# A graph layer's edge batches, spread differently over the passes beside them, and its denominators by one product

## The chip, the cores and the metric

The kernel is one program on one core of a Trainium2 chip. The metric is the device time in microseconds, from start to end of one execution. A core has five engines that run side by side and wait for one another by semaphores: TensorE (PE, with PEld for its weight loads), VectorE (DVE), ScalarE (ACT), GpSimd (POOL) and SyncE (SP), the last of which here only issues DMAs.

## What is computed

For 3125 nodes of 256 features, 50000 edges sorted by destination:

```python
xn = _layernorm(x, axis=-1)
x = x + gnn(xn, edges) + mix(xn)        # graph attention with 4 heads; mixing with 8 heads
x = x + ffn(_layernorm(x, axis=-1))     # 8 experts, 2 per token

# gnn: h = xn @ W; per edge e = exp(leaky_relu(a_src[src] + a_dst[dst]) - m[dst])
msg = alpha[:, :, None] * h[src]
out = jax.ops.segment_sum(msg, dst, num_segments=N)

# mix, per head of 32 features: a quadratic form of the query over sums of the keys
y = A * einsum(qn, qn, kv_mod) + scale**2 * einsum(qn, kv) + scale**4 * vsum
y_norm, y = (y[..., :1], y[..., 1:])
y = y / y_norm
```

`y_norm` is the denominator: one number per node and head, by which the 32 results of the head are divided.

## The kernel before

Nodes lie in 25 tiles of 128. Between the projections at the start and the experts at the end stands one long stretch in which two jobs run interleaved: the mixing, in two passes over the nodes, and the messages of the edges.

**The edges** are cut into 110 batches (`NBT`) of four slots with 128 edges each. For a batch, POOL gathers the source rows from DRAM with four indirect DMAs into one of 8 buffers (`gather`, L874). It does so in one loop over all batches; ahead of batch b it waits until batch b - 8 is summed. DVE builds a one-hot of the destinations (`edge_batches`, L1910). ACT scales the rows by the edge weights, head by head (`scaled_messages`, L1010): 16 operations for a batch below `early`; from `early` on DVE scales two of the four slots in one operation (L1918) and ACT does the other 8. PE multiplies one-hot and rows (`aggregate`, L1308) into two banks of PSUM, and DVE adds each bank to its node tile (`accumulate`, L1900). PE sums batch b - 1 where its order has batch b, and DVE adds b - 2 there.

**The mixing.** The first pass (steps 0 to 28 of a loop that each engine has in its own order) projects, normalizes and expands keys, and sums products of keys with values on PE (L1337 to L1344); DVE makes the products of pairs (`pairs`, L1891) and the normalized vectors (L1852 to L1882), ACT squares, copies and norms. Steps 29 to 32 turn the sums into coefficients. The second pass has 14 groups (a block of 512 nodes, the last of 128, times two halves of the features), each with four steps (`c` = 0 to 3), 56 in all and one at the end. In each step PE makes sums of pairs of a query's features (`pair_sums`, L1511), ACT squares them (L1124), and PE multiplies the squares of the step before by the coefficients (`use`, L1523, L1528, L1530). One bank of PSUM, number 5, takes in turn, one per step: `gram_products` (L1479), from which DVE makes `tq` (L2080); `half_shifts` (L1485); `denominators` (L1491): four small products of `tq` with four columns of `blocks`, which DVE completes, inverts and copies out over 32 columns each (L2094 to L2096); and `spread` (L1500): four transposes of that, which ACT copies to `rbc` (L1135). With `rbc` DVE makes the quotients (L2088) at the next step 0. In steps 2 and 3 PE also projects a finished node tile (`mix_out`, L1469, in bank 5 too), which DVE adds (L2100). `blocks` is 128 by 128, with ones in four blocks of 32 on the diagonal.

**The order.** The function `edges(step)` says which batches stand in a step; all engines use it. Before, a step from 8 to 32 has two (`ER`), so `early` is 50, and the second pass takes the other 60 as 17 per 16 steps (`EN`, `ED`). The first of a step's batches stands ahead of the rest of the step's mixing on ACT, DVE and PE, the others later in it.

Of the kernel before, what the change touches and what calls it, by code (L numbers as in the profile page):

```python
# [10 lines left out]
ALU = mybir.AluOpType  # L11
ACT = mybir.ActivationFunctionType
# [4 lines left out]
P = 128  # L17
N = 3125
# [3 lines left out]
MH, MD = 8, 32  # L22
# [4 lines left out]
KD = D // P  # L27
# [3 lines left out]
QC = P // MD  # L31
# [14 lines left out]
NBT = NS // SB  # L46
NBUF, OB = 8, 3
KA = 2
EN, ED = 17, 16
ER = 2  # L50
assert NS % SB == 0 and NG * GE == EPAD
ACOL = D + 2 * GH
PAD_DST = 4096
# [71 lines left out]
def gps_layer(nc, x, src, dst, wcat, wgt, att_src, att_dst, gbias, bqkv, wpt, bproj, temp,  # L125
# [3 lines left out]
    def sb(name, shape, dt=F32):  # L129
        return ctx.enter_context(nc.sbuf_tensor(name, shape, dt))  # L130

    def sem(name):
        return ctx.enter_context(nc.semaphore(name))
# [12 lines left out]
    with ctx:  # L146
# [26 lines left out]
        identf = sb("identf", [P, P])  # L173
        onesf = sb("onesf", [P, P])
        lower = sb("lower", [P, P])
        blocks = sb("blocks", [P, P])
# [62 lines left out]
        tq, rbc = ([view(A, o + (2 * q + u) * BW, BW) for u in range(2)] for q in range(2))  # L239
# [17 lines left out]
        sv = [sb(f"sv{g}", [P, 1]) for g in range(KD)]  # L257
        pairf = sb("pairf", [P, NQC, P])
        pair16 = sb("pair16", [P, P])


        gb = [view(A, RG0 + u * SB * TE * ACOL, SB * TE * ACOL, "p (k c) -> p k c", c=ACOL) for u in range(NBUF)]
# [26 lines left out]
        rt = view(A, G20 + 356, 16)  # L289
# [100 lines left out]
        S_EDGE = S_BULK + 1  # L390
        S_A = S_T + 4
        S_END = S_A + ZR + 1
        early = ER * (S_A - S_EDGE)

        T_KP = 5
        KW = MD + SQ
# [9 lines left out]
        def edges(step):  # L406

            def due(s):
                if s < S_EDGE:
                    return 0  # L410
                if s < S_A:
                    return ER * (s - S_EDGE)
                return min(NBT, early + (s - S_A) * EN // ED)
            return range(due(step), NBT if step == S_END - 1 else due(step + 1))

        def mixed(r, slot):

            n = max(0, 2 * (r - KD) + slot)
            return min(n, NT)

        def width(b):
            return min(BW, NP - b * BW)
# [125 lines left out]
        s_z16 = sem("half_shift_sums")  # L548
        s_z16s = sem("half_shift_squares")
        s_dn = sem("denominators_summed")  # L550
        s_den = sem("denominators_read")


        s_ksq = sem("key_squares")
# [4 lines left out]
        s_bias = sem("biases_added")  # L559
        s_side = sem("side_products")  # L560
        s_sided = sem("side_products_read")
        s_rb = sem("inverses_spread")
        s_rbc = sem("inverses_in_sbuf")


        o = 0
# [90 lines left out]
        def over(v, n):  # L657

            return ap(v, 0, [list(q) for q in v.ap] + [[0, n]])
# [270 lines left out]
        def _(act):  # L930
# [186 lines left out]
            def squares_of_sums(n):  # L1117
                r, c = n // NQC, n % NQC
                w = width(r // KD)
                for half in range(2):  # L1120
                    act.wait_ge(s_z, 2 * n + half + 1)
                    if n >= 2 and not half:
                        act.wait_ge(s_zu, n - 1)
                    A_.activation(zsq[n % 2][:, 2 * half:2 * half + 2, 0:w], ps[:, 2 * half:2 * half + 2, 0:w], ACT.Square)\  # L1124
                      .then_inc(s_zs, 1)
                if c == 1:
                    act.wait_ge(s_z16, r + 1)
                    if r:
                        act.wait_ge(s_y, r)
                    A_.activation(z16[:, 0:w], ps[:, 5, 0:w], ACT.Square).then_inc(s_z16s, 1)  # L1130
                if c == 3:
                    act.wait_ge(s_rb, r + 1)
                    if r >= 2:
                        act.wait_ge(s_yT, r - 1)
                    A_.copy(rbc[r % 2][:, 0:w], ps[:, 5, 0:w]).then_inc(s_rbc, 1)  # L1135
            for n in range(ZR + 1):
                if n < ZR:
                    squares_of_sums(n)
# [47 lines left out]
        def _(pe):  # L1186
# [300 lines left out]
            def denominators(r):  # L1487
                w = width(r // KD)
                pe.wait_ge(s_z16s, r + 1)
                for j in range(w // P):  # L1490
                    last = MM(ps[:, 5, j * QC:(j + 1) * QC], tq[r % 2][:, j * P:(j + 1) * P], blocks[:, 0:P:MD],  # L1491
                              start=True, stop=True)
                last.then_inc(s_dn, 1)

            def spread(r):
                w = width(r // KD)
                pe.wait_ge(s_den, r + 1)
                pe.wait_ge(s_mor, mixed(r, 1))
                for j in range(w // P):
                    last = TR(ps[:, 5, j * P:(j + 1) * P], tq[r % 2][:, j * P:(j + 1) * P], identf[:, :])  # L1500
                last.then_inc(s_rb, 1)

            def pair_sums(n):
                r, c = n // NQC, n % NQC
# [27 lines left out]
            for n in range(ZR + 1):  # L1532
                r, c = n // NQC, n % NQC
                if n < ZR:
                    pair_sums(n)
                if n:
                    use(n - 1)
                if n < ZR:
                    (gram_products, half_shifts, denominators, spread)[c](r)
                edge_sums(edges(S_A + n))  # L1540
                if n < ZR and c >= 2 and r >= KD:
                    if c == 2:
                        pe.wait_ge(s_den, r + 1)
                    else:
                        pe.wait_ge(s_rbc, r + 1)
                    mix_out(mixed(r, c - 2))
            aggregate(NBT - 1)
            for m in range(mixed(RQ, 0), NT):
# [76 lines left out]
        def _(dve):  # L1625
# [13 lines left out]
            V.memset(ssmin[:, 0:MH], (EPS_N / QSCALE) ** 2)  # L1639
            V.memset(ssmin[:, MH:2 * MH], EPS_N ** 2)  # L1640
            V.memset(cnt, 0.0)
            V.memset(offs, 0.0)
            st(V.memset(blocks[:, :], 0.0))
            for h in range(QC):
# [429 lines left out]
            def gram_terms(r):  # L2074
                b, g = r // KD, r % KD
                w = width(b)
                dve.wait_ge(s_t, r + 1)
                if r >= 2:
                    dve.wait_ge(s_rb, r - 1)
                V.scalar_tensor_tensor(tq[r % 2][:, 0:w], ps[:, 5, 0:w], sk[g][:, 0:1], qT[:, g, b * BW:b * BW + w],  # L2080
                                       ALU.add, ALU.mult).then_inc(s_tq, 1)

            def quotients(r):
                b, g = r // KD, r % KD
                w = width(b)
                dve.wait_ge(s_y, r + 1)
                dve.wait_ge(s_rbc, r + 1)
                V.scalar_tensor_tensor(yT[b % 2][:, g, 0:w], ps[:, 4, 0:w], sv[g][:, 0:1], rbc[r % 2][:, 0:w],  # L2088
                                       ALU.add, ALU.mult).then_inc(s_yT, 1)

            def inverses(r):
                n = width(r // KD) // P * QC
                dve.wait_ge(s_dn, r + 1)
                st(V.tensor_scalar(rt[:, 0:n], ps[:, 5, 0:n], float(N), None, ALU.add))  # L2094
                st(V.reciprocal(rt[:, 0:n], rt[:, 0:n]))
                V.tensor_copy(tq[r % 2][:, 0:n * MD].rearrange("p (n c) -> p n c", c=MD), over(rt[:, 0:n], MD)).then_inc(s_den, 1)  # L2096

            def add_mixed(m):
                dve.wait_ge(s_mo, m + 1)
# [2 lines left out]
            for n in range(ZR + 1):  # L2102
                r, c = n // NQC, n % NQC
                edge_batches(edges(S_A + n))
                if c == 0 and r < RQ:
                    gram_terms(r)
                if c == 0 and r:
                    quotients(r - 1)
                if c == 2:
                    inverses(r)  # L2110
                if n < ZR and c >= 2 and r >= KD:
                    add_mixed(mixed(r, c - 2))
# [211 lines left out]
```

## Time and profile before

| | us |
|---|---|
| median of 3 runs | 1359.82 (1358.73 to 1360.74) |
| the profiled execution | 1356.39 |
| its span, first to last instruction | 1354.7 |
| PE busy | 1169.9 (86%) |
| DVE busy | 797.6 (59%) |
| POOL busy | 741.8 (55%) |
| ACT busy | 713.7 (53%) |

The stages can be told by their lines: the first pass with edges runs from 289 us (step 9) to about 459, the middle steps to 521, the second pass to 834, then come the second layer norm, the choice of experts and, from 936 us on, the experts. Times in a row are microseconds from the span's start. A timeline row is start, duration, engine, line, operation and, in brackets, the engine's idle time ahead of it with what ended it; "issue" there is time in which it waited for nothing that the profile shows. A matmul of this type counts as two instructions.

### The profile page before, as it was taken

The numbers are of one execution on the slowest core, as the hardware profiler recorded it, in microseconds if no ns is written. First come the engines' busy times: TensorE is split into PE (matmuls) and PEld (weight loads), VectorE is DVE, ScalarE is ACT, GpSimd is POOL, SyncE is SP. The second block draws the span as 40 slices with busy tenths as digits, with TensorE's granted clock in tenths as the row PEclk, the third lists the DMA queues.
The fourth block names the chain that finished last, engine by engine and source line by source line (L and its number), as shares of the span: only waits on it lengthen the run. The fifth ranks groups of instructions, "written<-read, shape, count | busy, mean of one in ns | idle before, by whom it ended". The sixth has DMA issues, their size and how long they took to land.

```text
span 1354.7 us, 25698 instructions
## 1 busy us (share of the span) xinstructions
PE 1169.9 (86%) x7992; PEld 851.8 (63%) x7993; DVE 797.6 (59%) x1680; ACT 713.7 (53%) x2419; POOL 741.8 (55%) x690
## 2 busy tenths in 40 slices
PE   5989756778888879999999995557999999999996
PEld 4655433345555555555545564457999999999995
DVE  7789779789999855445454457975323322322321
ACT  2700011599999999777777774331333333333331
POOL 5577302877777777777777775702333333333322
PEclk9989867989999879999999998558999999999998
DMA  6654664333333333333333335951212112212211
GB/s 206 224 163 151 215 217 157 92 107 102 103 103 100 99 101 101 117 102 117 115 116 101 114 113 181 388 201 32 35 35 40 31 34 37 33 33 35 34 22 13
DMA packets 69857, 146.34 MB, mean 108 GB/s; under 512 B 16040, under 2 KB 44028, under 8 KB 68604
## 3 DMA queue, kind: packets, MB, share of 16 engines
q0 software_dynamic: 34688, 74.47, 21.5%
q1 hardware_dynamic: 33292, 67.96, 14.3%
q10 hardware_dynamic: 1776, 2.65, 0.6%
q8 instruction: 53, 0.87, 0.2%
q14 instruction: 48, 0.39, 0.1%
HBM read 125.55 MB, written 20.41 MB: 108 GB/s over the span
## 4 chain that ended last, share of the span: by engine, by line
PE 56%; DVE 22%; ACT 6%; issue 6%; POOL 5%; DMA 2%; DVEq 2%; SPq 1%; POOLq 0%; ACTq 0%
PE ps L1608 15%; PE ps L1618 14%; PE ps L1308 6%; POOL arena L874 5%; ACT arena L1010 5%; DVE arena L1891 4%; PE ps L1246 4%; PE ps L1511 3%; PE ps L1523 3%; PE ps L1215 2%; DVE acc L1900 1%; DVEq L1895 1%; PE ps L1255 1%; DVE arena L1848 1%; PE ps L1469 1%
## 5 line engine op out<-in xcount | busy, mean ns | idle before, releaser
L874 POOL DMA_INDIRECT arena<-h_d,tables x440 | 455.0, 1034 | 135.2 <-issue 129.8
L1010 ACT ACTIVATE arena<-arena 128x64 f32<-128x64 f32 x1280 | 317.5, 337 | 3.2 <-DMA arena<-h_d,tables 3.2
L1308 PE MATMUL ps<-arena 128*128 128x264 f32 x880 | 226.1, 402 | 20.8 <-DVE acc L1900 11.3
L916 POOL DMA_INDIRECT out<-acc,tables x56 | 89.0, 1589 | 254.9 <-DVE acc L2283 241.3
L1608 PE MATMUL ps<-acc 128*128 128x128 f32 x1792 | 211.2, 277 | 0.0
L1608 PEld LDWEIGHTS ps<-acc 128*128 128x128 f32 x1792 | 206.7, 194 | 0.1
L1308 PEld LDWEIGHTS ps<-arena 128*128 128x128 f32 x880 | 163.5, 196 | 64.9 <-issue 33.5
L1618 PE MATMUL ps<-arena,acc 128*128 x896 | 202.5, 379 | 0.0
L1177 ACT ACTIVATE acc<-ps,b_s 128x128 f32<-128x128 f32 x448 | 128.2, 369 | 120.1 <-PE ps L1608 120.0
L1618 PEld LDWEIGHTS ps<-arena,acc 128*128 128x128 f32 x896 | 166.0, 190 | 20.3
L2271 DVE COPY acc<-arena 128x1024 f32 x112 | 80.4, 718 | 121.9 <-PE ps L1608 121.4
L1900 DVE TENSOR_TENSOR acc<-acc,ps 128x264 f32 x220 | 93.3, 424 | 76.8 <-PE ps L1308 53.7
L1124 ACT ACTIVATE arena<-ps 128x1024 f32<-128x1024 f32 (+1 forms) x112 | 98.3, 929 | 71.1 <-PE ps L1511 71.1
L2280 DVE TENSOR_TENSOR acc<-ps,arena 128x256 f32<-128x256 f32 x56 | 23.8, 425 | 160.9 <-PE ps L1618 158.1
L1168 ACT COPY acc<-ps 128x256 f32<-128x256 f32 x56 | 20.9, 373 | 170.0 <-PE ps L1597 170.0
L1337 PE MATMUL ps<-arena 128*32 128x512 f32 (+1 forms) x400 | 60.8, 681 | 32.4 <-DVE arena L1891 32.2
L1891 DVE TENSOR_TENSOR arena<-arena,ps 128x1920 f32<-128x1920 f32 x40 | 85.8, 2146 | 4.5 <-ACT ps L1045 4.5
L850 POOL DMA_INDIRECT arena<-asr_d,arena x64 | 72.1, 1127 | 29.7 <-issue 19.2
L1325 PE MATMUL ps<-arena 128*128 128x512 f32 (+1 forms) x200 | 76.8, 530 | 0.3 <-ACT arena L1057 0.3
L1910 DVE TENSOR_TENSOR arena<-iota_f,tables 128x512 f32<-128x512 f32 x110 | 75.3, 685 | 0.0
L1246 PE MATMUL ps<-arena 128*100 128x328 bf16 x384 | 65.4, 323 | 11.3 <-DVE arena L1832 8.4
L1246 PEld LDWEIGHTS ps<-arena 128*100 128x100 bf16 x384 | 48.3, 133 | 32.4 <-DVE arena L1832 14.4
(379 smaller groups left out, 1545.0 us busy)
## 6 DMA issues: line engine op xcount, KB each, us to landing
arena<-dl_d SPq DMA_DIRECT2D x22, 640.0 KB, 7.0
arena<-lo_d SPq DMA_DIRECT2D x16, 656.0 KB, 4.2
arena<-h_d,tables POOLq DMA_INDIRECT x440, 2.8
arena<-in_w SPq DMA_DIRECT2D x4, 1664.0 KB, 11.7
arena<-in_w SPq DMA_DIRECT2D x4, 1632.0 KB, 25.9
arena<-hi_d SPq DMA_DIRECT2D x16, 287.0 KB, 4.8
h_d<-arena SPq DMA_DIRECT2D x25, 128.0 KB, 4.4
xn_d<-acc SPq DMA_DIRECT2D x5, 640.0 KB, 4.4
```

The source lines that it names most:

```text
L874: pool.indirect_dma_start(gb[u][:, k, 0:D], None, h_d, bass.IndirectOffsetOnAxis(tsrc[:, j:j + 1], 0)).then_inc(s_gg[u], 16)
L916: pool.indirect_dma_start(out, bass.IndirectOffsetOnAxis(pidx[:, j:j + 1], 0), ys[j % 2], None, bounds_check=N - 1, oob_is_err=False, comp ...
L1010: ins = A_.activation(v, v, ACT.Copy, scale=wm[:, m + k, h:h + 1])
L1124: A_.activation(zsq[n % 2][:, 2 * half:2 * half + 2, 0:w], ps[:, 2 * half:2 * half + 2, 0:w], ACT.Square)\
L1177: last = A_.activation(hT[u][:, c, :], ps[:, 1 + 2 * u + n_, (c % 4) * P:(c % 4 + 1) * P], ACT.Relu, bias=b1_s[:, ds(ej * HC + c, 1)])
L1246: last = MM(ps[0:NT * GH, n % 5, 0:EF], tsp[:, s, :], lob[i // 2 % LB][:, col], start=(s == 0), stop=(s == 2))
L1308: last = MM(ps[:, 6 + s, 0:ACOL], oh[b % OB][:, m, :], gb[u][:, m, :], start=(k == 0), stop=(k == TE - 1))
L1608: last = MM(ps[:, 1 + 2 * (u % 2) + n_, c * P:(c + 1) * P], w1c[n_][:, k, c * P:(c + 1) * P], xfT[u % 2][:, k, :], start=(k == 0), stop=(k ...
L1618: last = MM(ps[:, 5 + u % 2, 0:D], hT[u % 2][:, c, :], w2_s[:, ds(e, 1), c, :].rearrange("p o n -> p (o n)"), start=(c == 0), stop=(c == H ...
L1891: V.tensor_tensor(phi[g].rearrange("p h (r i) -> p h r i", i=MD)[:, :, 1:SQ], k0, k1, ALU.mult).then_inc(s_phi, 1)
L1900: V.tensor_tensor(q, q, ps[:, 6 + s, 0:ACOL], ALU.add).then_inc(s_accd, 1)
L2271: V.tensor_copy(w1c[n_], w1_s[:, ds(e, 1), :, n_ * HH:(n_ + 1) * HH].rearrange("p o k n -> p (o k) n"))\
```

## The change

Batches move from the first pass and the middle steps to the second pass: three per two steps in steps 8 to 28, one in each of steps 29 to 32, and 75 in 56 steps of the second pass. The order of batches stays, and so does the rule for where in a step they stand. `early`, the batch from which DVE scales two slots, follows: 35.

The denominators come from one product with the whole of `blocks`, which gives each sum 32 times over, so that nothing needs spreading. ACT adds the number of nodes (`nodes`) in its copy, one step earlier; DVE inverts all columns in place, in step 3. The spread and two semaphores are gone; `tq` is free for the next but one group when the product is done.

```diff
-EN, ED = 17, 16
-ER = 2
+CN, CD = 3, 2
+EN, ED = 75, 56
...
-        early = ER * (S_A - S_EDGE)
+        early = (S_T - S_EDGE) * CN // CD + S_A - S_T
...
+                if s < S_T:
+                    return (s - S_EDGE) * CN // CD
                 if s < S_A:
-                    return ER * (s - S_EDGE)
+                    return (S_T - S_EDGE) * CN // CD + s - S_T
                 return min(NBT, early + (s - S_A) * EN // ED)
...
-                if c == 3:
-                    act.wait_ge(s_rb, r + 1)
+                if c == 2:
+                    act.wait_ge(s_dn, r + 1)
                     if r >= 2:
                         act.wait_ge(s_yT, r - 1)
-                    A_.copy(rbc[r % 2][:, 0:w], ps[:, 5, 0:w]).then_inc(s_rbc, 1)
+                    A_.activation(rbc[r % 2][:, 0:w], ps[:, 5, 0:w], ACT.Identity, bias=nodes[:, 0:1]).then_inc(s_rbc, 1)
...
             def denominators(r):
                 w = width(r // KD)
                 pe.wait_ge(s_z16s, r + 1)
-                for j in range(w // P):
-                    last = MM(ps[:, 5, j * QC:(j + 1) * QC], tq[r % 2][:, j * P:(j + 1) * P], blocks[:, 0:P:MD],
-                              start=True, stop=True)
-                last.then_inc(s_dn, 1)
-
-            def spread(r):
-                w = width(r // KD)
-                pe.wait_ge(s_den, r + 1)
-                pe.wait_ge(s_mor, mixed(r, 1))
-                for j in range(w // P):
-                    last = TR(ps[:, 5, j * P:(j + 1) * P], tq[r % 2][:, j * P:(j + 1) * P], identf[:, :])
-                last.then_inc(s_rb, 1)
+                MM(ps[:, 5, 0:w], blocks[:, :], tq[r % 2][:, 0:w], start=True, stop=True).then_inc(s_dn, 1)
...
                 if n < ZR and c >= 2 and r >= KD:
-                    if c == 2:
-                        pe.wait_ge(s_den, r + 1)
-                    else:
-                        pe.wait_ge(s_rbc, r + 1)
+                    pe.wait_ge(s_rbc, r + 1)
+                    pe.wait_ge(s_mor, mixed(r, c - 2))
                     mix_out(mixed(r, c - 2))
...
             def inverses(r):
-                n = width(r // KD) // P * QC
-                dve.wait_ge(s_dn, r + 1)
-                st(V.tensor_scalar(rt[:, 0:n], ps[:, 5, 0:n], float(N), None, ALU.add))
-                st(V.reciprocal(rt[:, 0:n], rt[:, 0:n]))
-                V.tensor_copy(tq[r % 2][:, 0:n * MD].rearrange("p (n c) -> p n c", c=MD), over(rt[:, 0:n], MD)).then_inc(s_den, 1)
+                w = width(r // KD)
+                dve.wait_ge(s_rbc, r + 1)
+                st(V.reciprocal(rbc[r % 2][:, 0:w], rbc[r % 2][:, 0:w]))
...
-                if c == 2:
+                if c == 3:
                     inverses(r)
```

## Rows read from the trace of the kernel before

**Rows 1.** Busy time by stretch: length, PE, PEld, DVE, ACT, POOL, clock, DMA, GB/s.
```profile
289.00:459.00 170.00, 145.68 (x1200) 89.14 (x1192) 157.69 (x274) 159.41 (x661) 130.40 (x131) 1.00 0.35 101
521.00:796.00 275.00, 271.40 (x1489) 143.74 (x1488) 134.30 (x281) 210.31 (x587) 211.33 (x210) 1.00 0.38 110
```

**Rows 2.** Groups by line, POOL, 420 to 826.9: busy, mean ns, idle and its releasers.
```profile
L874 POOL DMA_INDIRECT arena<-h_d,tables x308 | 312.2, 1014 | 95.0 <-issue 90.8 <-PE ps L1308 4.2
```

**Rows 3.** One line's view, L874: shortest, median and longest ns of all gathers.
```profile
L874 POOL DMA_INDIRECT arena<-h_d,tables x440: 952/957/2564, 237.0 to 825.9; - x147
```

**Rows 4.** Timeline of POOL, gathers: start, duration, idle ahead.
```profile
420.00 0.96 POOL L874 DMA_INDIRECT arena<-h_d,tables  x1 [0.30 <-issue]
...
463.29 0.96 POOL L874 DMA_INDIRECT arena<-h_d,tables  x1 [1.43 <-PE ps L1308]
...
825.89 0.96 POOL L874 DMA_INDIRECT arena<-h_d,tables  x1 [0.30 <-issue]
```

**Rows 5.** Timeline of ACT: scalings of batches 1, 34 and 109, and the first squares.
```profile
280.73 3.93 ACT L1010 ACTIVATE arena<-arena 128x64 f32<-128x64 f32 x16
...
455.50 3.93 ACT L1010 ACTIVATE arena<-arena 128x64 f32<-128x64 f32 x16
...
522.73 1.91 ACT L1124 ACTIVATE arena<-ps 128x1024 f32<-128x1024 f32 x2
...
829.49 0.82 ACT L1010 ACTIVATE arena<-arena 128x64 f32<-128x64 f32 x3 [3.15 <-DMA arena<-h_d,tables]
```

**Rows 6.** Timeline of DVE in the first pass.
```profile
285.13 2.15 DVE L1891 TENSOR_TENSOR arena<-arena,ps 128x1920 f32<-128x1920 f32 x1 [1.92 <-ACT ps L1045]
...
288.97 0.43 DVE L1900 TENSOR_TENSOR acc<-acc,ps 128x264 f32 x1 [0.88 <-issue]
...
452.34 0.42 DVE L1900 TENSOR_TENSOR acc<-acc,ps 128x264 f32 x1
...
453.62 0.24 DVE L1852 RECIPROCAL arena<-arena 128x16 f32<-128x16 f32 x1
...
458.59 0.43 DVE L1900 TENSOR_TENSOR acc<-acc,ps 128x264 f32 x1 [0.65 <-issue]
```

**Rows 7.** Timeline of DVE and POOL together, at two gather starts.
```profile
597.84 0.49 DVE L2096 COPY arena<-arena 128x512 f32<-128x512 f32 x1
597.87 0.95 POOL L874 DMA_INDIRECT arena<-h_d,tables  x1 [0.30 <-issue]
...
643.26 0.68 DVE L1918 TENSOR_TENSOR arena<-arena 128x512 f32<-128x512 f32 x1
643.34 1.44 POOL L874 DMA_INDIRECT arena<-h_d,tables  x1 [0.30 <-issue]
```

**Rows 8.** Timeline of PE in the second pass.
```profile
605.69 2.02 PE L1308 MATMUL ps<-arena 128*128 128x264 f32 x8 [1.20 <-ACT arena L1010]
...
627.89 0.66 PE L1500 MATMUL ps<-identf,arena 128*128 128x128 f32 x4
...
628.39 1.95 PE L1308 MATMUL ps<-arena 128*128 128x264 f32 x8
...
639.81 1.13 PE L1485 MATMUL ps<-arena,pair 128*128 128x512 f32 x2
...
640.77 1.94 PE L1308 MATMUL ps<-arena 128*128 128x264 f32 x8
...
642.65 1.14 PE L1511 MATMUL ps<-arena,pairf 32*128 32x512 f32 x8
...
644.72 1.05 PE L1491 MATMUL ps<-blocks,arena 128*128 128x4 f32 x8
...
645.63 2.03 PE L1308 MATMUL ps<-arena 128*128 128x264 f32 x8
```

**Rows 9.** Groups by line and shape, DVE: two of the reciprocals.
```profile
L2095 DVE RECIPROCAL arena<-arena 128x16 f32<-128x16 f32 x12 | 3.0, 253 | 0.4
...
L2139 DVE RECIPROCAL arena<-arena 128x100 f32<-128x100 f32 x1 | 0.8, 778 | 0.0
```

More of the change, by code:

```diff
@@ L259, in gps_layer @@
         pair16 = sb("pair16", [P, P])
+        nodes = sb("nodes", [P, 1])
         gb = [view(A, RG0 + u * SB * TE * ACOL, SB * TE * ACOL, "p (k c) -> p k c", c=ACOL) for u in range(NBUF)]
@@ L550, in gps_layer @@
         s_dn = sem("denominators_summed")
-        s_den = sem("denominators_read")
         s_ksq = sem("key_squares")
@@ L561, in gps_layer @@
         s_sided = sem("side_products_read")
-        s_rb = sem("inverses_spread")
-        s_rbc = sem("inverses_in_sbuf")
+        s_rbc = sem("denominators_in_sbuf")
         o = 0
@@ L1538, in _ @@
                 if n < ZR:
-                    (gram_products, half_shifts, denominators, spread)[c](r)
+                    if c < 3:
+                        (gram_products, half_shifts, denominators)[c](r)
                 edge_sums(edges(S_A + n))
                 if n < ZR and c >= 2 and r >= KD:
-                    if c == 2:
-                        pe.wait_ge(s_den, r + 1)
-                    else:
-                        pe.wait_ge(s_rbc, r + 1)
+                    pe.wait_ge(s_rbc, r + 1)
+                    pe.wait_ge(s_mor, mixed(r, c - 2))
                     mix_out(mixed(r, c - 2))
@@ L1641, in _ @@
             V.memset(cnt, 0.0)
+            V.memset(nodes[:, :], float(N))
             V.memset(offs, 0.0)
@@ L2078, in gram_terms @@
                 if r >= 2:
-                    dve.wait_ge(s_rb, r - 1)
+                    dve.wait_ge(s_dn, r - 1)
                 V.scalar_tensor_tensor(tq[r % 2][:, 0:w], ps[:, 5, 0:w], sk[g][:, 0:1], qT[:, g, b * BW:b * BW + w],
@@ L2086, in quotients @@
                 dve.wait_ge(s_y, r + 1)
-                dve.wait_ge(s_rbc, r + 1)
                 V.scalar_tensor_tensor(yT[b % 2][:, g, 0:w], ps[:, 4, 0:w], sv[g][:, 0:1], rbc[r % 2][:, 0:w],
```

## The prediction

> **What bounds the kernel now.** I read the engines' busy time by stretch first. The first pass (289 to 459 us) has DVE at 157.7 and ACT at 159.4 of 170 us; the second pass (521 to 796) has PE at 271.4 of 275 us [rows 1]. Neither table shows the third resource: POOL reads as 77% busy in both, which looks like room. The row of its gathers says otherwise. From 420 us to the last gather the 308 of them took 312.2 us of work and 95.0 us of idle, nearly all "issue", that is, waiting for nothing: 407.2 us, or 1.322 us each, without a gap [rows 2]. The shortest takes 0.952 us [rows 3], and each has 0.30 us of issue before it [rows 4], so about 1.26 us is the usual spacing of unhindered gathers; a batch of four needs 5.04 us and takes 5.29 on average [rows 2]. So POOL is a queue that only loses time when it is held.
>
> It is held in one place. The gather of batch b waits until batch b-8 is summed (eight buffers). Counting gathers in the POOL timeline, the one at 420.00 is the first of batch 33, the one at 463.29 the first of batch 41, with 1.43 us of idle that PE's L1308 ended; 276 gathers later the last starts at 825.89, and ACT's scaling waits 3.15 us for its data [rows 4, 5]. After 463.29 no gather waits for PE by more than the 0.30 it has anyway. So the end of the second pass hangs on two things that arrive together: PE, saturated, and POOL, whose clock was set in the first pass.
>
> **Part 1, the batches that move.** Due lists by the diff: steps 8 to 28 take 1, 2, 1, 2, ... (31 in all, before 42), steps 29 to 32 one each (4, before 8), the second pass 75 instead of 60. `early` falls from 50 to 35.
>
> First pass. DVE is the bound: step 25 begins with the accumulation at 458.59, step 9 with that at 288.97, 16 steps, 10.60 us each [rows 6]. A batch costs DVE two accumulations and a one-hot; the second batch of a step runs from 452.34 to 453.62, 1.28 us [rows 6]. Of steps 9 to 24 the eight even ones lose their second batch: 8 x 1.28 = 10.2 us. Step 8 loses one too, and there ACT was late: its 16 scalings from 280.73 took 3.93 us and DVE then waited 1.92 us at 285.13 for ACT [rows 5, 6]; with DVE's one-hot that is about 2.6 us. Step 25 then begins at 458.59 - 10.2 - 2.6 = 445.8. ACT loses 3.94 us per batch, but DVE does not follow: its own work is nearly all of the step. Bounds for the gain: 10 us if ACT and DVE wait for each other more, 16 if part of the 0.65 us of issue ahead of a step's first accumulation goes too.
>
> Now POOL. At step 25 batch 24 is summed some 2.5 us after 445.8 (an estimate: the accumulation's 0.43 and PE's 1.9 for a batch, see below), which frees the buffer of batch 32; so batch 32 is gathered from 448.6 and batch 33, behind it on POOL, from 453.7. Before, batch 33 started at 420.00 [rows 4]: **the queue stands 33.7 us further back**, because a pair of steps now frees only 3 buffers in 19.8 us, for which POOL needs 15.1. From here on it is held no more: the steps behind 25 are shorter and sum one or two batches each, in less than the 5.04 us per batch that POOL takes.
>
> The rest is 77 batches, 33 to 109. At the old 5.29 each they end 33.7 us later; at the bare 5.04 they would end at 453.7 + 388 = 841.8, which is 15 us later than 826.85 (825.89 and its 0.96). The excess over 5.04 has a visible cause: a gather that starts while a DVE instruction with two SBUF inputs is running lasts until that ends. At 643.34 the weighting L1918 ran from 643.26 to 643.94 and the gather took 1.44 us; at 597.84 the copy L2096, with one input, ran across a gather's start and it took 0.95 [rows 7]. Each late batch has two such instructions, L1910 and L1918; the number per gather hardly changes, but when POOL is the bound, L1918 follows the landing of its batch at a fixed distance and can hit the same gather every time. I take 5.30 per batch (nearest the row's 5.29), bounds 5.04 and 5.5 (a hit by L1918 and half a one by L1910 in each). Sum: 453.7 + 77 x 5.30 = 861.8, against 826.85: **+35 us**; bounds +15 and +50.
>
> The Trainium skill, "SBUF — State Buffer", section "Who interferes with whom", has the rule that goes with these rows: VectorE instructions with two SBUF inputs contend with GpSimd's reads, those with one input outside the two-port modes don't. By that rule, the trace agrees.
>
> **Does anything hide it?** PE's side of the new second pass: ACT scales ten batches instead of 16 between step 25 and the first squares. Before that lasted from 455.50 to 522.73, 67.2 us, 16 x 3.94 of it scaling [rows 5]; now from 455.5 - 12.8 = 442.7 it is 39.4 of scaling and the same 4.2 beside it, to 486. The second pass starts 36 us earlier. PE's work in it: 15 more batches at 1.88 us (640.77 to 642.65) = +28 [rows 8]. A second batch in a step makes PE wait for ACT, 1.20 us at 605.69 where the step has nothing else for PE [rows 8], about 0.7 on average: 15 more, +10. The denominators (part 2) -6. So PE alone would be 32 us longer from a start 36 us earlier: ready some 4 us sooner than before. POOL's end at 862 is far behind that, so PE, ACT and DVE will wait for gathers, from about the 55th batch on (the lead at 486 is some four batches, and PE asks for one every 4.5 us against 5.3). PE's savings and losses in the second pass are therefore worth nothing; the end goes by POOL. What follows the last gather (landing, scaling, sum) stays [rows 5], and everything behind depends on it.
>
> **Part 2, the denominators.** PE: four small products (644.72 to 645.63, 0.91 us) become one of 512 columns, as L1485 at 639.81 (0.96); the four transposes of the spread go (627.89 to 628.39, 0.50) [rows 8]: -0.45 us for each of 12 full groups and less for two short ones, -6 us of PE time, all of it under POOL. ACT: the copy stays, one step earlier, now waiting for the product; behind that wait on ACT stand the step's scalings, and for these PE's sum of the next batch; PE gives the product about when ACT's squares end, so 0 to 0.6 us a group, hidden. DVE: the three small instructions go (0.9 us) and a reciprocal of 512 columns comes. Its price stands in no row; from 0.253 us at 16 columns and 0.778 at 100 [rows 9] I work out 6.25 ns per column, so 3.35 us (estimate; bounds 0.8, that of 100 columns, and 4). Behind it on DVE stand the mix addition and the next one-hot; DVE had 134 of 275 us busy in that pass [rows 1], so that is slack. Cost at the end: 0, unless it holds gathers (second rival).
>
> **The sum.** The profiled run took 1356.39 us, span 1354.7, 3.4 us under the median 1359.82. 1356.39 + 35 = 1391; on the median, 1395. I forecast 1394.
>
> **Rivals.** (1) Faster: *the gathers keep up and PE sets the end*, 4 us sooner and with the waits for the last gather gone as much as 7: 1353 to 1356. It decides if POOL could do 308 gathers between 453.7 and about 820, that is 1.19 us each. Against: no gather in 440 is spaced under 1.25. It would also hold if steps 9 to 24 took 7.9 us or less, so that batch 33 starts at 420 and the queue is not set back; DVE's own work forbids that [rows 1, 6]. (2) Slower still: *the reciprocal holds the gathers*. A gather that comes into its 3.35 us waits for the end, on average about 2.7 us, 12 times: +32, 1426. For: it reads and writes SBUF, beside POOL. Against: it has one input, as the copy at 597.84 that held nobody [rows 7]. The same page of the Trainium skill ("SBUF — State Buffer", "Who interferes with whom") says that copies and tensor-scalar operations can enter a two-port mode in which GpSimd is fully blocked; no run here shows a reciprocal do so. (3) *The excess vanishes*: with DVE waiting for gathers, its two-input instructions fall between gather starts: 5.04 to 5.1 per batch, +15 to +20, about 1375 to 1380. (4) The change brings its 36 us forward and something behind the second pass absorbs the delay: nothing in the windows behind 834 speaks for it; it would read as no change.
>
> **How the numbers follow.** Forecast (5.1 to 5.5 a batch, 1378 to 1412): 79%. Rival 2, 1413 to 1430: 7%. Rival 3: 6%. Rival 1: 5%. Rival 4 and the unforeseen: 3%. The range 1374 to 1413 holds the forecast and rival 3. A difference under 0.2% (2.7 us) can't be told from none. Faster by more: 5%; within: 3%; slower: 92%.
>
> **What would show it.** Right: POOL's gathers of L874 idle for PE's L1308 by 2 us and more in the first pass; the first of batch 33 near 454; the second pass from about 486 (squares L1124); in it large waits of ACT's L1010 for gathered rows and PE's L1308 behind ACT; the last gather near 862. Wrong: a first pass that shortens by more than 16 us, gathers spaced under 1.25 us, PE as full as before to the end, or gathers of 3 us beside the reciprocal.

## The result, and the profile after

The changed kernel takes **1388.38 us** (median of 4 runs, 1386.62 to 1392.4) against 1359.4 of the kernel before, measured beside it: 1.0225 times as long, 95% interval 1.0206 to 1.0243. The forecast was 1394, range 1374 to 1413. The profiled execution took 1386.62 us, 30.2 more than that of before, and its span is 1384.9, also 30.2 more.

Line numbers move: the gathers are L875 now, ACT's scaling L1011, PE's sum L1309, the accumulation L1890, the one-hot L1900, the weighting on DVE L1908, the new reciprocal L2083, the squares L1125.

The stretches of the changed kernel, with the columns of [rows 1]: the first pass, now to 446 us, most of the second pass, and its last 70 us.

```profile
289.00:446.00 157.00, 132.63 (x1136) 77.66 (x1128) 143.79 (x246) 127.31 (x516) 95.13 (x97) 1.00 0.28 83
484.00:796.00 312.00, 293.93 (x1481) 152.18 (x1480) 187.26 (x312) 237.29 (x693) 239.28 (x239) 1.00 0.37 110
796.00:866.00 70.00, 50.97 (x291) 34.41 (x289) 37.08 (x73) 34.28 (x137) 45.69 (x47) 0.90 0.35 101
```

DVE still fills the first pass (143.8 of 157 us), ACT has room there now. In the last 70 us no engine is full: PE, which before was busy for 66.9 of the 70 us that end with the last sum, has 51.0 of 70, and TensorE's mean granted clock, 1.00 there before, is 0.90. Something that isn't busy time sets the end.

POOL's gathers by group (as [rows 2]): first the 132 ahead of batch 33 (237 to 454.9 us), then the 308 from batch 33 to the last (to 856), then the last 33 of these alone (from 814.5).

```profile
L875 POOL DMA_INDIRECT arena<-h_d,tables x132 | 142.0, 1076 | 76.0 <-PE ps L1309 40.6 <-issue 35.4
L875 POOL DMA_INDIRECT arena<-h_d,tables x308 | 307.3, 998 | 93.9 <-issue 89.6 <-PE ps L1309 4.3
L875 POOL DMA_INDIRECT arena<-h_d,tables x33 | 31.5, 953 | 10.1 <-issue 8.8 <-PE ps L1309 1.2
```

For the kernel before, the 132 gathers from 237 to 420 us, and the last 31 from 785 us on:

```profile
L874 POOL DMA_INDIRECT arena<-h_d,tables x132 | 142.8, 1082 | 40.2 <-issue 39.0 <-PE ps L1308 1.2
...
L874 POOL DMA_INDIRECT arena<-h_d,tables x31 | 32.4, 1046 | 9.4 <-issue 9.1 <-PE ps L1308 0.3
```

This is the whole result in five lines. Ahead of batch 33 the gathers themselves take as long as before, but POOL idles 76.0 us instead of 40.2, and 40.6 of that ends with PE's sum L1309: the wait for a free buffer. The rest, 308 gathers, has no such waits (the 4.3 us put down to PE are single gaps of the usual 0.30) and takes 401.2 us instead of 407.2 [rows 2]. So the start of batch 33 moves by 35.8 of idle less 0.8 of work, +35.0 us, and the rest gives 6.0 back.

POOL's timeline of the changed kernel, as [rows 4]: the last hold, the first gather of batch 33, four gathers at 507 to 511 us, three near the end, and the last.

```profile
449.44 1.35 POOL L875 DMA_INDIRECT arena<-h_d,tables  x1 [5.28 <-PE ps L1309]
...
454.98 0.96 POOL L875 DMA_INDIRECT arena<-h_d,tables  x1 [0.30 <-issue]
...
507.43 1.26 POOL L875 DMA_INDIRECT arena<-h_d,tables  x1 [0.30 <-issue]
509.00 0.95 POOL L875 DMA_INDIRECT arena<-h_d,tables  x1 [0.31 <-issue]
510.25 0.95 POOL L875 DMA_INDIRECT arena<-h_d,tables  x1 [0.30 <-issue]
511.51 0.96 POOL L875 DMA_INDIRECT arena<-h_d,tables  x1 [0.30 <-issue]
...
844.82 0.95 POOL L875 DMA_INDIRECT arena<-h_d,tables  x1 [0.30 <-issue]
...
847.33 0.95 POOL L875 DMA_INDIRECT arena<-h_d,tables  x1 [0.30 <-issue]
848.59 0.95 POOL L875 DMA_INDIRECT arena<-h_d,tables  x1 [0.30 <-issue]
...
854.88 0.95 POOL L875 DMA_INDIRECT arena<-h_d,tables  x1 [0.30 <-issue]
```

DVE's timeline of the changed kernel: step 25's first accumulation, the copy that ends the middle steps, a one-hot and the reciprocal that comes soon behind it, a weighting and a one-hot near the end, and the last accumulation.

```profile
445.58 0.43 DVE L1890 TENSOR_TENSOR acc<-acc,ps 128x264 f32 x1 [0.64 <-issue]
...
485.10 0.48 DVE L2058 COPY arena<-ps 32x128 f32<-32x128 f32 x2 [5.08 <-PE ps L1457]
...
507.18 0.69 DVE L1900 TENSOR_TENSOR arena<-iota_f,tables 128x512 f32<-128x512 f32 x1
...
508.72 3.35 DVE L2083 RECIPROCAL arena<-arena 128x512 f32<-128x512 f32 x1
...
847.58 0.69 DVE L1908 TENSOR_TENSOR arena<-arena 128x512 f32<-128x512 f32 x1 [2.77 <-DMA arena<-h_d,tables]
...
848.86 0.68 DVE L1900 TENSOR_TENSOR arena<-iota_f,tables 128x512 f32<-128x512 f32 x1
...
863.78 0.43 DVE L1890 TENSOR_TENSOR acc<-acc,ps 128x264 f32 x1 [0.46 <-PE ps L1309]
```

ACT's last scaling ahead of the second pass, and the first squares:

```profile
483.29 3.93 ACT L1011 ACTIVATE arena<-arena 128x64 f32<-128x64 f32 x16
491.88 1.94 ACT L1125 ACTIVATE arena<-ps 128x1024 f32<-128x1024 f32 x2 [4.66 <-PE ps L1501]
```

The waits of the changed kernel from 480 to 866 us: total, times, longest.

```profile
POOL arena L875 <- issue: 83.8, 275, 0.3
...
DVE arena L1908 <- DMA arena<-h_d,tables: 57.8, 27, 4.3
...
ACT arena L1011 <- DMA arena<-h_d,tables: 47.3, 23, 3.9
PE ps L1309 <- ACT arena L1011: 24.1, 16, 3.3
```

POOL waits for nothing but its own issue, DVE and ACT wait for gathered rows, PE waits for ACT. Before, ACT waited for rows just once at the very end [rows 5].

### The profile page after: what moved, and what is told of

Its sections match the earlier page's. It is cut to its first block, busy times and chain, and to the rows that moved or that the text cites. A ratio compares the mean times of both kernels' runs of the same rounds, so it can differ in the third digit from the quotient of the medians.

```text
span 1384.9 us, 25306 instructions
## 1 busy us (share of the span) xinstructions
PE 1175.1 (85%) x7870; PEld 843.8 (61%) x7871; DVE 837.9 (61%) x1668; ACT 690.6 (50%) x2299; POOL 733.8 (53%) x690
## 4 chain that ended last, share of the span: by engine, by line
PE 54%; DVE 23%; POOL 9%; issue 6%; DMA 3%; ACT 3%; DVEq 1%; SPq 1%; POOLq 0%; ACTq 0%
PE ps L1597 15%; PE ps L1607 14%; POOL arena L875 9%; PE ps L1309 6%; DVE arena L1881 6%; PE ps L1247 4%; PE ps L1501 2%; PE ps L1513 2%; PE ps L1216 1%; PE ps L1256 1%; ACT arena L1011 1%; DMA arena<-h_d,tables 1%; DVE acc L1890 1%; DVEq L1885 1%; PE ps L1326 1%
## 5 line engine op out<-in xcount | busy, mean ns | idle before, releaser
L875 POOL DMA_INDIRECT arena<-h_d,tables x440 | 449.3, 1021 | 169.8 <-issue 125.0
L1011 ACT ACTIVATE arena<-arena 128x64 f32<-128x64 f32 x1160 | 288.9, 337 | 47.3 <-DMA arena<-h_d,tables 47.3
L1309 PE MATMUL ps<-arena 128*128 128x264 f32 x880 | 227.7, 405 | 37.4 <-ACT arena L1011 24.8
L1309 PEld LDWEIGHTS ps<-arena 128*128 128x128 f32 x880 | 164.8, 196 | 101.2 <-issue 72.5
L1890 DVE TENSOR_TENSOR acc<-acc,ps 128x264 f32 x220 | 93.4, 424 | 78.2 <-PE ps L1309 54.0
L1125 ACT ACTIVATE arena<-ps 128x1024 f32<-128x1024 f32 (+1 forms) x112 | 98.0, 926 | 55.4 <-PE ps L1501 55.0
L1908 DVE TENSOR_TENSOR arena<-arena 128x512 f32<-128x512 f32 x75 | 51.6, 689 | 57.8 <-DMA arena<-h_d,tables 57.8
L1900 DVE TENSOR_TENSOR arena<-iota_f,tables 128x512 f32<-128x512 f32 x110 | 75.4, 686 | 0.0
```

The source lines that it names most:

```text
L875: pool.indirect_dma_start(gb[u][:, k, 0:D], None, h_d, bass.IndirectOffsetOnAxis(tsrc[:, j:j + 1], 0)).then_inc(s_gg[u], 16)
L1011: ins = A_.activation(v, v, ACT.Copy, scale=wm[:, m + k, h:h + 1])
L1309: last = MM(ps[:, 6 + s, 0:ACOL], oh[b % OB][:, m, :], gb[u][:, m, :], start=(k == 0), stop=(k == TE - 1))
L1890: V.tensor_tensor(q, q, ps[:, 6 + s, 0:ACOL], ALU.add).then_inc(s_accd, 1)
```

## The experiments

Three theories were set against one another. **A**, the forecast's: the ring of eight buffers sets the gather queue back while the slower first pass runs, and the last gather sets the end. **B**: the second pass is longer because 15 more batches load its engines. **C**: the new denominators, their reciprocal above all, cost something. The table has all kernels, each time from the kernel's own first gather (which lies between 235.06 and 238.93 us in the profiles): when batch 33 is started, when the last gather ends, and when the last accumulation ends. A ratio is to runs of the kernel before at the same occasion, whose median lay between 1356.65 and 1359.4 us, so ratios compare better than medians.

| kernel | batch 33 | last gather | last sum | median us | ratio to before, 95% |
|---|---|---|---|---|---|
| before | 183.0 | 589.9 | 597.2 | 1359.4 | 1 |
| changed | 217.9 | 618.8 | 627.2 | 1388.38 | 1.0225 (1.0206 to 1.0243) |
| new denominators alone | 184.3 | 586.2 | 593.7 | 1355.87 | 0.9988 (0.9972 to 1.0003) |
| moved batches alone | 217.8 | 615.6 | 624.8 | 1384.6 | 1.0207 (1.0186 to 1.0228) |
| first pass's batches only | 217.9 | 617.8 | 626.3 | 1384.97 | 1.021 (1.0189 to 1.0232) |
| changed, seven buffers | 223.1 | 624.6 | 633.1 | 1391.28 | 1.0246 (1.0225 to 1.0267) |
| before, seven buffers | 187.6 | 593.3 | 601.0 | 1358.67 | 1.0008 (0.9994 to 1.0021) |
| changed, three gathers | 217.6 | 580.5 | 602.9 | 1359.52 | 1.0008 (0.999 to 1.0026) |
| before, three gathers | 182.3 | 570.8 | 595.2 | 1351.85 | 0.9957 (0.9938 to 0.9976) |
| middle steps' batches only | 183.1 | 584.9 | 596.0 | 1356.83 | 0.9995 (0.9984 to 1.0006) |
| changed, one-input weighting | 221.1 | 619.2 | 629.0 | 1388.32 | 1.022 (1.0199 to 1.0241) |
| denominators and one-input weighting | 183.0 | 583.4 | 592.6 | 1350.68 | 0.9957 (0.9942 to 0.9972) |
| the same, middle steps' batches moved | 183.1 | 582.7 | 593.8 | 1354.41 | 0.9973 (0.9962 to 0.9984) |
| before, one-input weighting | 183.0 | 580.0 | 596.3 | 1355.84 | 0.9991 (0.9979 to 1.0003) |

**1. The denominators alone, and the moved batches alone.** The changed kernel with the old schedule:

```diff
-CN, CD = 3, 2
-EN, ED = 75, 56
+EN, ED = 17, 16
+ER = 2
...
-        early = (S_T - S_EDGE) * CN // CD + S_A - S_T
+        early = ER * (S_A - S_EDGE)
```

> The denominators alone, with the batches where they stood before (two per step, 17 per 16 steps). Theory A (the gather queue, set back in the first pass, sets the end): nothing sets the queue back here, its last gather stays within 2 us of 826.9; the second pass loses 6 us of PE work, so at most the part of the end that PE held is won: 1354 to 1360, -4 to +1 us against before. Rival B (the 15 more batches load PE and the engines beside it): the same, the spread's 6 us of PE come off: 1353 to 1355. Rival C (the reciprocal of 512 columns, 3.34 us, costs): slower, +5 us or more.

The moved batches alone are the same lines the other way round, in the kernel before:

> The moved batches alone, with the denominators as before. Theory A: the queue is set back as in the changed kernel, batch 33 starts near 455, and the six microseconds more of PE work lie under it: 1387 to 1390, the whole +29. Rival B (PE's load in the second pass): 6 us more than the changed kernel, 1393 to 1396. Rival C (the reciprocal costs): faster than the changed kernel by what it costs, 1380 or less.

Measured 0.9988 and 1.0207. The gathers ahead of batch 33 and behind it, for the denominators alone:

```profile
L873 POOL DMA_INDIRECT arena<-h_d,tables x132 | 142.0, 1075 | 42.1 <-issue 37.8 <-PE ps L1307 4.3
...
L873 POOL DMA_INDIRECT arena<-h_d,tables x308 | 307.5, 998 | 95.0 <-issue 88.1 <-PE ps L1307 6.9
```

and for the moved batches alone:

```profile
L876 POOL DMA_INDIRECT arena<-h_d,tables x132 | 142.3, 1078 | 75.5 <-PE ps L1310 40.1 <-issue 35.4
...
L876 POOL DMA_INDIRECT arena<-h_d,tables x308 | 304.2, 988 | 93.9 <-issue 88.7 <-PE ps L1310 5.2
```

The batches carry the loss and the 40 us of holds, so C falls as its cause. Two expectations were missed: with the denominators alone the last gather ended at 823.60, 3.2 us sooner than before where 2 were allowed, and the moved batches alone took 1384.6, under theory A's 1387 to 1390. The intervals of 1.0207 and 1.0225 overlap, so these runs don't exclude a small cost of the denominators beside the moved batches: with them the 308 gathers take 3.1 us longer (307.3 for 304.2), though none that started beside a reciprocal did.

**2. Only the eleven batches of the first pass.** The middle steps keep two each:

```diff
-        early = (S_T - S_EDGE) * CN // CD + S_A - S_T
+        early = (S_T - S_EDGE) * CN // CD + 2 * (S_A - S_T)
...
-                    return (S_T - S_EDGE) * CN // CD + s - S_T
+                    return (S_T - S_EDGE) * CN // CD + 2 * (s - S_T)
...
-EN, ED = 75, 56
+EN, ED = 71, 56
```

> The changed kernel, but the four middle steps keep two batches each, so that only the eleven batches of steps 8 to 28 move: 31 before the middle steps, 8 in them, 71 over the 56 steps. Theory A (the gather queue is set back by the buffer ring while the first pass runs, and its last gather sets the end): batch 33 is gathered near 455 us and the last gather ends near 855, as in the changed kernel; 1384 to 1390 us. A rival, that each batch moved into the second pass costs its share there (11 of 15, of 29 us): 1378 to 1382 us. No theory expects the second pass to begin before 499 us (four batches of ACT's scaling, 3.9 us each, come back ahead of it).

Measured 1384.97, as theory A had it and outside the rival's 1378 to 1382. Its holds:

```profile
L875 POOL DMA_INDIRECT arena<-h_d,tables x132 | 142.2, 1077 | 75.7 <-PE ps L1309 40.3 <-issue 35.4
```

The first squares came at 501.60 us, 9.7 later than in the changed kernel, with four batches fewer behind them, and little changed at the end. The two offset one another for PE (an estimate from the prediction's prices: 4 x (1.88 + 0.7) = 10 us), so this run tells which batches matter, not that PE doesn't set the end; that is shown by experiment 5.

**3. Only the four batches of the middle steps.** The reverse: two per step in the first pass (`CN, CD = 2, 1`), one per middle step, 64 in the second pass, new denominators.

> The changed kernel with two batches per step in the first pass as before; only the four batches of the middle steps move (46 and 64 batches). Theory A: the queue passes the first pass as it did before, batch 41 near 463, and is held nowhere behind it; the last gather stays within 4 us of 826.9, though the second pass starts some 12 us earlier: 1352 to 1360, no difference from the denominators alone beyond 4 us. So nearly all of the +29 lies in the 11 batches that leave the first pass. Rival B: four of fifteen batches moved, so some 8 us of the 29, 1363 to 1367. Rival D (the earlier start of the second pass is a gain by itself): 10 us or more faster than before, under 1350.

Measured 0.9995. The queue isn't set back (183.1), the second pass starts at 508.39, 14.3 us sooner than before [rows 5], and the time stays. The last gather came at 822.06, 4.8 us sooner than before where 4 were allowed, but the last sum came 11.1 us behind it instead of 7.3. PE doesn't set this end alone, since ACT and DVE still wait for the rows of the last four batches:

```profile
ACT arena L1011 <- DMA arena<-h_d,tables: 9.0, 4, 3.9
```

```profile
821.01 3.86 PE L1309 MATMUL ps<-arena 128*128 128x264 f32 x8 [1.97 <-ACT arena L1011]
...
829.60 3.03 PE L1309 MATMUL ps<-arena 128*128 128x264 f32 x8 [1.80 <-DVE acc L1890]
```

Behind these waits the sums on PE took 3.03 to 3.86 us instead of some 2.0 [rows 8], with a granted clock of 0.5 from 817 to 827 us (1.2 of 2.4 GHz), where the kernel before has 1.00 to its last sum. That takes back most of what the gathers won. An earlier second pass was no gain by itself here.

**4. The ring one buffer shorter.** Theory A rests on the ring. A ninth buffer was not tried; one was taken away, in both kernels, here for POOL (the other engines count in the same way):

```diff
+RING = 7
...
-                u = b % NBUF
-                if b >= NBUF:
-                    pool.wait_ge(s_agg, SB * (b - NBUF + 1))
+                u = b % RING
+                if b >= RING:
+                    pool.wait_ge(s_agg, SB * (b - RING + 1))
```

> The changed kernel with a ring of seven buffers in place of eight. Theory A: each batch waits for the sum of the seventh before it, so that the queue leaves the first pass one batch further back: batch 33 near 460.2 instead of 454.98, the last gather some 5.2 us later (one batch of POOL): 1390 to 1396, +4 to +7 against the changed kernel. Rival B (the work of 15 more batches in the second pass): no buffer is short there, no change, within 2 us of the changed kernel.

> The kernel before with a ring of seven buffers. Theory A: the one hold of 1.1 us at the end of its first pass becomes one of some 6, and every gather behind it is 5 us later: 1361 to 1366, +3 to +7. Rival B: no change, within 2 us, as PE was full in the second pass anyway.

In the changed kernel batch 33 moved back by 5.2 us and the last gather by 5.8, the time by 2.9 (1391.28 less 1388.38; the two were timed at different occasions, and their intervals overlap). In the kernel before the queue went back by 4.6 us and the last gather by 3.4, but the time only by 0.08%, an interval that ends at 0.21%, 2.9 us. That is under what was expected. The places in the timelines are as theory A says; what a buffer costs in time these intervals can't tell from nothing in either kernel.

**5. Gathers made cheap.** From batch 8 on only three of four gathers are issued, in both kernels; the fourth slot keeps old rows, and the waits for landings count three.

```diff
-                for k in range(SB * TE):
+                for k in range(SB * TE if b < NBUF else SB * TE - 1):
```

> The changed kernel with three of a batch's four gathers left out from the ninth batch on being one (three are made, the fourth slot keeps the rows it had): every other instruction stays, POOL's work per batch falls from 5.04 to 3.78 us. Theory A: the queue catches up soon after the first pass and PE sets the end of the second pass, which starts at 490.7 us and has some 333 us of PE's work: all done near 826 to 832 instead of 863.8, so 1350 to 1357, -31 to -38 against the changed kernel. Rival B (the batches' work on PE, ACT and DVE in the second pass): no change, 1386 to 1390.

> The kernel before with the same part left out: three gathers per batch from the ninth batch on. Theory A: PE is at 98.7% in its second pass and the last gather came only some 3 us late, so -2 to -6 us: 1353 to 1358, and the changed kernel with three gathers is no slower than this one by more than 3 us. Rival B: the difference between the two kernels stays at 29 us without the gathers.

The changed kernel falls from a ratio of 1.0225 to 1.0008, 1359.52 us, above theory A's 1350 to 1357. The kernel before falls to 0.9957, by 5.6 us (1357.46 to 1351.85 at that occasion). With 77 x 1.26 = 97 us less for POOL the last gather ends 22 and 24 us ahead of the last sum, so this shows what the passes cost when gathers don't bind: 1359.52 - 1351.85 = 7.7 us more for the changed kernel, more than expected. Theory B is real but small: about 8 us that lie hidden under 29. The other 21 or so are what the late gathers cost on top.

**6. The weighting with one SBUF input.** DVE's product of rows and weights, L1908 or L1918, has two inputs in SBUF and lengthens a gather that starts beside it [rows 7]. Eight multiplications by a scalar per partition do the same work:

```diff
-                        v = gb[u][:, 0:KA, 0:D].rearrange("p k (h c) -> p k h c", c=GD)
-                        V.tensor_tensor(v, v, over(wm[:, m:m + KA, 0:GH], GD), ALU.mult).then_inc(s_msg, 1)
+                        for k in range(KA):
+                            for h in range(GH):
+                                v = gb[u][:, k, h * GD:(h + 1) * GD]
+                                ins = V.tensor_scalar(v, v, wm[:, m + k, h:h + 1], None, ALU.mult)
+                        ins.then_inc(s_msg, 1)
```

In the changed kernel:

> The changed kernel with the second pass's weighting on DVE as eight multiplications of 64 columns by a scalar per partition (one SBUF input each) instead of one product of two SBUF inputs. If the weighting holds a gather of nearly every batch there, as the forecast's 5.30 us per batch had it, the last gather ends 15 to 20 us sooner, near 838, and the time is 1368 to 1375 us. If the trace is read rightly, that the weighting, released by a landing, starts a quarter of a microsecond behind a gather's start and misses it once POOL is what all wait for, only the few hits of the stretch before fall away: last gather 849 to 852, time 1382 to 1386 us.

Measured 1388.32, no change. The first theory, a hit by the weighting in nearly every batch, is out. The second, 2 to 6 us, missed as well: the 308 gathers became a mere 2.7 us shorter (307.3 to 304.6), and this profile's 132 gathers ahead of them took 3.1 us longer:

```profile
L875 POOL DMA_INDIRECT arena<-h_d,tables x132 | 141.1, 1069 | 80.0 <-PE ps L1309 44.6 <-issue 35.4
...
L875 POOL DMA_INDIRECT arena<-h_d,tables x308 | 304.6, 989 | 93.8 <-issue 89.9 <-PE ps L1309 4.0
```

The 3.1 arise before the weighting runs at all, since batch 35 is the first to have it; they lie in the first hold, ahead of batch 8, which is 5.87 us where the changed kernel has 2.60. Why that hold was longer is not settled.

With the new denominators and the old schedule, then with the middle steps' batches moved as in 3, and then in the kernel before, with nothing else changed:

> The denominators alone, and DVE's weighting of a late batch's two slots by eight operations of 64 columns with one SBUF input and a weight per partition, in place of one with two SBUF inputs. Theory A: a gather that starts beside them isn't lengthened any more; of the 10.7 us of lengthening in the second pass about half stays (the one-hots), the last gather comes 4 to 6 us sooner and PE, freed of the spread, can follow: 1350 to 1355. Rival E (an operation with one SBUF input holds gathers too, if its data comes and goes in SBUF alone): lengthened gathers beside the new operations, 1358 or more.

> Two batches per step in the first pass and one per middle step (46 ahead of the second pass, 64 in it), the new denominators, and the second pass's weighting on DVE as eight multiplications of 64 columns by a scalar per partition, with one SBUF input each. Theory A: the gathers are not set back (batch 33 near 420 us) and nearly free of holds by DVE, last gather near 817; PE, fuller than before, then sets the end some 10 us behind it: 1347 to 1354 us, that is, no more than 3 us to either side of the same weighting with the old batches (1350.68). If the earlier second pass is worth something once the gathers are short, it is under 1346.

> The kernel before, with nothing changed but the second pass's weighting on DVE: eight multiplications of 64 columns by a scalar per partition, one SBUF input each. Its gathers should be lengthened by 6 to 8 us less behind the first squares, as with the new denominators (10.7 without, 7.5 with), the last gather should end 3 to 6 us sooner, and the time be 0.994 to 0.998 of the kernel before, 1350 to 1355 us, if that gain belongs to the weighting alone. If it needed the new denominators with it, the ratio is 0.998 to 1.001.

Measured 0.9957, 0.9973 and 0.9991. **The first beats both kernels**: 1350.68 us, 37.7 less than the changed kernel and 0.4% under the kernel before. The second came out just above its upper expectation (1354.41 against 1354): again nothing from an earlier second pass. In the third, the 308 gathers,

```profile
L874 POOL DMA_INDIRECT arena<-h_d,tables x308 | 302.9, 984 | 94.4 <-issue 93.0 <-PE ps L1308 1.4
```

took 9.9 us less than before [rows 2], the last gather came as much sooner where 3 to 6 us were expected, and the time fell by 0.09%, with an interval that holds no change. The last sum lies 16.3 us behind the last gather there, and DVE and ACT wait for no row in the last 36 us: PE had the end. In the kernel before, POOL and PE arrive together, as the forecast said. Easing PE (the denominators, 0.9988) or POOL (0.9991) alone can't be told from no change; both together give 0.9957. That it takes both is a reading that fits, but it is not shown: the intervals of the denominators alone and of both touch at 0.9972, the denominators alone already bring the last sum 3.5 us sooner, with both 4.6, and in experiment 5 POOL alone was eased in the kernel before and gave 0.9957 too. Of that gain the profile has only 2.0 us at the last sum; another 3.3 lie in the experts (415.9 us from their first matmul to the end of the span, 419.2 before), which the edit doesn't touch.

## Why the prediction came out as it did

**The first pass.** Step 25 was to begin at 445.8 and began at 445.58. Batch 33 was to start at 453.7 and started at 454.98: batch 32 came 0.8 us later than forecast (449.44 for 448.6), and its four gathers took 0.5 more than the bare 5.04 (a one-hot beside the first, 1.35 us). The queue's setback, forecast as 33.7 us, was 35.0. That the first pass shortens, and that just this costs time, was the heart of the forecast and holds: of the moved batches the eleven of the first pass carry the whole loss (experiment 2).

**The price of the 77 batches, mis-sized.** The forecast took 5.30 us per batch, the trace has 401.2 / 77 = 5.21. With the setback 1.3 too short and 77 x 0.09 = 7 us too long behind it, the last gather came at 855.83 instead of 861.8: +29.0 for +35. That term is what separates 1394 from 1388. The 5.30 was the old row carried over. What should have kept it from falling was that "L1918 follows the landing of its batch at a fixed distance and can hit the same gather every time", and that failed. For batches 101 to 108 the distance is nearly fixed, 2.74 to 2.85 us from the start of the last gather, but it misses. Near the end L1908 starts at 847.58, 2.76 us after the last gather of its batch (844.82): two spacings of 1.26 us and a quarter of a microsecond. It ends at 848.27, before the next gather starts at 848.59; the one-hot behind it, 848.86 to 849.54, falls between that start and the next, too. Of the last 33 gathers the mean is 953 ns, that is no lengthening at all, where the kernel before had 1046. Rival 3 had this mechanism, and it holds for the end of the pass alone: over all 77 batches the weighting lengthened 14 gathers before and 14 after. What fell is the share of the one-hots: they lengthened 27 gathers instead of 40 by more than 0.1 us, by 7.9 us in all instead of 11.6.

The forecast's words that a gather beside such an instruction "lasts until that ends" are wrong too. The gather at 507.43 meets the one-hot of 507.18 to 507.87 and is lengthened by 0.31 us; the one at 643.34 [rows 7], with 0.60 of L1918 still to come, by 0.49. In both kernels every gather that such a 128x512 instruction lengthened lost what was left of it less 0.12 to 0.14 us, and no more. The Trainium skill, "SBUF — State Buffer", section "Who interferes with whom", says that a VectorE instruction with two SBUF inputs contends with GpSimd where that reads SBUF. The runs agree: of the 66 gathers that started beside the weighting in one-input form (before, one-input weighting) the longest took 1.02 us, where 14 of 17 beside the two-input form took 1.24 to 1.45. One line of the kernel before shows both sides: 4 gathers that started beside L1891 with both inputs in SBUF took 2.43 to 2.56 us, 51 beside L1891 with one input in PSUM 0.95 to 0.97.

**The start of the second pass, missed by 6 us.** The forecast counted ACT's scalings: done at 486. ACT was done at 483.29 + 3.93 = 487.2, but the squares waited 4.66 us more for PE's pair sums, to 491.88. The middle steps' own chain came to light: DVE's copy L2058 waited 5.08 us for PE's L1457 at 485.10. ACT's ten batches no longer hide it. It cost nothing, since POOL set the end (experiment 2 starts 9.7 us later still).

**What hides the delay.** "PE alone would be ready some 4 us sooner than before" was wrong: with cheap gathers the changed kernel is 7.7 us slower, not faster. From the first squares to the last sum it took 840.59 - 493.49 = 347.1 us there, the kernel before 310.9 (from 521.45 to 832.30): 36 more where the forecast had 32, from a start 28 us earlier instead of 36. So the first rival's 1353 to 1356 was priced too low as well; it would have been near the 1359.52 of experiment 5. The conclusion stood since POOL was later than either: its margin held, not the working. The engines do wait for gathers, but from batch 75 on (DVE's first wait is at 681.93), not from about the 55th: the full ring's lead lasted longer. What follows the last gather, which was to stay, took 8.4 us instead of 7.4. Why is not settled; TensorE's granted clock fell to 0.57 from 854 to 858 us, behind waits of PE, and a sum there took 3.47 us instead of 2.02, which may have its part in it.

**The reciprocal** was to take 3.35 us and takes 3.344:

```profile
L2083 DVE RECIPROCAL arena<-arena 128x512 f32<-128x512 f32 x12 | 40.1, 3344 | 0.0
...
L2083 DVE RECIPROCAL arena<-arena 128x128 f32<-128x128 f32 x2 | 1.9, 945 | 0.0
```

The second rival, that it holds gathers, is refuted: the three gathers inside the one at 508.72 took 0.95, 0.95 and 0.96 us, and so did all 31 gathers that started inside any. The denominators were to be worth nothing, and alone they are (0.9988, an interval that holds 1); together with shorter gathers the time falls to 0.9957 (experiment 6). The absorption of the fourth rival didn't show: last sum +30.0, span +30.2.

## What to carry to other kernels

A queue that loses time only when it is held can set the end from hundreds of microseconds away: ask of every producer behind a ring how late its work starts when the consumer gets less to do per step, and not only how busy it is. When two resources arrive together, an edit that eases one can measure as nothing; it is worth trying again with the other eased before it is dropped, though the runs here don't prove that both were needed. Where an instruction released by a landing can disturb the queue that fed it, work out its phase against that queue before a price is put on it.

## What was not expected

A reciprocal of 512 columns on DVE occupies it for 3.34 us without any effect on gathers beside it, while a two-input product of 0.69 us lengthens one by up to 0.50. The eight 64-column multiplications that replace this product take twice its time (1.43 us at 646.82 in the kernel that beats both, where they follow a one-hot) and disturb nothing: of the 62 gathers that started beside them the longest took 1.02 us. The Trainium skill, "SBUF — State Buffer", section "Who interferes with whom", says that tensor-scalar operations can enter a two-port mode that contends with GpSimd, when their operands meet its conditions; these, float32 with 64 columns, showed no sign of it beyond those 0.07 us.

DVE's timeline of that kernel, and POOL's:

```profile
645.88 0.69 DVE L1898 TENSOR_TENSOR arena<-iota_f,tables 128x512 f32<-128x512 f32 x1
...
646.82 1.43 DVE L1908 TENSOR_SCALAR arena<-arena 128x64 f32<-128x64 f32 x8
```

```profile
646.60 0.95 POOL L873 DMA_INDIRECT arena<-h_d,tables  x1 [0.30 <-issue]
647.86 0.95 POOL L873 DMA_INDIRECT arena<-h_d,tables  x1 [0.30 <-PE ps L1307]
```
